# Slot tiles of a mixture-of-experts stage: tokens transposed by a DMA transfer instead of by TensorE, on one Trainium2 core

**Profile.** One profiled execution on the slowest core, in us unless ns is written; L12 is line 12 of the kernel. 1 busy time (PEld: TensorE's weight loads), 2 busy tenths in 40 slices (PEclk: granted clock), 3 DMA queues, 4 the chain that ended last, 5 costly groups with the idle time before them and its releaser, 6 DMA issues.

```text
span 582.0 us, 11876 instructions
## 1 busy us (share of the span) xinstructions
PE 504.0 (87%) x3522; PEld 304.7 (52%) x3523; DVE 348.0 (60%) x819; ACT 188.1 (32%) x333; POOL 309.2 (53%) x341
## 2 busy tenths in 40 slices
PE   3979788797988879897784999999999999999990
PEld 2445344454545445464442666666666666666650
DVE  2688968688586768878480444454454454454440
ACT  2565526446463555655220111111111111111110
POOL 1033665646657464676342365656556566566561
PEclk9989889899998989999997999999999999999995
DMA  7992447547454865545332155455445445445442
GB/s 261 414 339 75 134 127 149 187 58 231 95 125 163 143 190 84 189 88 189 71 93 73 40 87 94 73 80 94 78 77 90 85 75 88 89 72 89 91 73 37
DMA packets 35384, 71.14 MB, mean 122 GB/s; under 512 B 10592, under 2 KB 10848, under 8 KB 34848
## 3 DMA queue, kind: packets, MB, share of 16 engines
q0 software_dynamic: 9920, 21.01, 20.6%
q1 hardware_dynamic: 20688, 31.73, 16.7%
q10 hardware_dynamic: 4752, 18.09, 13.9%
HBM read 47.31 MB, written 23.50 MB: 122 GB/s over the span
## 4 chain that ended last, share of the span: by engine, by line
DMA 38%; DVE 25%; PE 14%; issue 12%; SPq 3%; ACT 2%; POOLq 1%; POOL 1%; another core or an unknown queue 1%; DVEq 0%; ACTq 0%
DMA out<-rows,add_rows 28%; DVE rows L1120 5%; DMA stage<-wsrc 5%; PE d_ps L1247 4%; PE g_ps L1223 3%; DMA meta<-meta_d 3%; PE u_ps L1223 2%; DVE wr L880 2%; DVE x_shift L898 2%; DMA meta_d<-slot_entry,slot_of 2%; SPq L341 2%; DVE act_t L811 1%; DVE act_h L802 1%; DVE act_h L805 1%
## 5 line engine op out<-in xcount | busy, mean ns | idle before, releaser
L811 DVE COPY act_t<-ht_ps 128x768 f16<-128x768 f16 x71 | 39.3, 554 | 101.6 <-PE ht_ps L1240 91.5
L520 POOL DMA_INDIRECT out<-rows,add_rows x39 | 62.6, 1605 | 66.0 <-DVE rows L1120 56.5
L1247 PE MATMUL d_ps<-ws,act_t 128*128 128x512 f16 x288 | 78.6, 425 | 15.9 <-DVE act_t L811 15.9
L642 ACT ACTIVATE act_hl<-act_h 128x352 f16<-128x352 f32 x71 | 35.2, 496 | 175.7 <-DVE act_h L805 175.7
L399 POOL TENSOR_TENSOR act_hl<-act_h,act_hl 128x352 f16<-128x352 f32 x71 | 62.0, 874 | 49.2 <-ACT act_hl L642 48.5
L1247 PE MATMUL d_ps<-wr,act_t 128*128 x351 | 82.1, 379 | 1.0 <-DVE act_t L811 1.0
L1223 PE MATMUL u_ps<-wr,slots_t 128*128 x468 | 82.6, 313 | 0.0
L394 POOL TENSOR_TENSOR wr<-stage,wr 128x1088 f32 (+1 forms) x28 | 63.1, 2254 | 33.2 <-ACT wr L632 33.1
L1223 PE MATMUL g_ps<-wr,slots_t 128*128 x468 | 76.2, 313 | 0.0
L637 ACT ACTIVATE act_h<-g_ps 128x352 f32<-128x352 f32 x71 | 32.5, 458 | 129.0 <-PE g_ps L1223 116.5
L1223 PE MATMUL g_ps<-ws,ring 128*128 128x352 f16 x384 | 64.5, 319 | 4.8 <-DVE act_h L805 4.8
(11 more groups left out here) (172 smaller groups left out, 673.4 us busy)
## 6 DMA issues: line engine op xcount, KB each, us to landing
stage<-wsrc ACTq DMA_DIRECT2D x32, 544.0 KB, 5.0
wr<-wsrc SPq DMA_DIRECT2D x4, 1088.0 KB, 15.5
wr<-xT SPq DMA_DIRECT2D x4, 1024.0 KB, 16.3
wr<-x SPq DMA_DIRECT2D x8, 512.0 KB, 4.8
x_d<-wr SPq DMA_DIRECT2D x16, 256.0 KB, 5.1
rows<-x_d SPq DMA_DIRECT2D x16, 256.0 KB
out<-rows SPq DMA_DIRECT2D x15, 256.0 KB, 3.6
hid_d<-wr SPq DMA_DIRECT2D x9, 256.0 KB, 4.4
```

The lines of the kernel that those rows point to most:

```text
L520: pool.indirect_dma_start(out=out, out_offset=bass.IndirectOffsetOnAxis(add_rows[:, 1 - r:2 - r], 0), in_=rows[:, 1 - r, :], in_offset=Non ...
L642: act.activation(act_hl[:, p, 0, 0:F], act_h[:, p, :], ACT.Copy).then_inc(hidden_high, 1)
L811: dve.tensor_copy(act_t[:, p, :, :, :], ht_v).then_inc(hidden_left, 1)
L1247: mm = pe.matmul(d_ps[:, :], act_t[:, p, a, c, :], w[:, b, DOWN + c * H:DOWN + (c + 1) * H], start=(first and c == 0 and i == 0), stop=(la ...
```

**Old kernel.**

| what | before |
|---|---|
| time, median of 3 (lowest to highest) | 590.43 us (589.14 to 591.04) |
| profiled execution: span | 582.0 us |
| TensorE matmul busy | 504.0 us (87%) |
| VectorE busy | 348.0 us (60%) |
| GpSimd busy | 309.2 us (53%) |
| ScalarE busy | 188.1 us (32%) |
| TensorE, 400 to 440 us of the span | 40.00 of 40.00 us busy |
| DMA share and rate, 400 to 440 us | 0.48, 85 GB/s |
| chain that ended last: largest line | DMA of the indirect add, 28% |

**Reference program.**

```python
x = x + tanh(g_xattn[0]) * xattn(layernorm(x), ctx_512, ...)
h = layernorm(x)
# ffn(h): h is (T, H), T = 2048, H = 512, E = 8, K = 2, F = 352
scores = softmax(h @ gate_weight.T)
topk_w, topk_idx = top_k(scores, K)
topk_w = topk_w / (sum(topk_w, axis=-1, keepdims=True) + 1e-20)
cw = zeros((T, E)).at[arange(T)[:, None], topk_idx].add(topk_w)
g = silu(einsum('th,efh->tef', h, w_gate)) * einsum('th,efh->tef', h, w_up)
expert_out = einsum('tef,ehf->teh', g, w_down)
y = einsum('te,teh->th', cw, expert_out) + swiglu(h, sw_gate, sw_up, sw_down)
x = x + tanh(g_ffn[0]) * y
```

**Modification.** TensorE no longer transposes the gathered tokens of a slot tile, and VectorE no longer copies them out of PSUM. SyncE issues a transposing DMA from the gathered tokens to `slots_t` (`turn_slot`), once the tile's gather has landed and the up product two tiles back is done; GpSimd's next gather into the same buffer waits for that transfer. SyncE's loads of lists run two tiles ahead of these transfers. The scaled rows have four buffers (in the space of `stage`) instead of two, so VectorE waits for the add four tiles back rather than two. The subtraction for the low half of the activation moves from GpSimd to VectorE, where it stands ahead of the scaling of the rows.

```diff
--- before.py
+++ after.py
@@ -94,6 +94,7 @@
         act_hl = sb("act_hl", [P, 2, 2, FP], fp16)
         act_t = sb("act_t", [P, 2, 2, FC, P], fp16)
         rows = sb("rows", [P, 2, H], fp32)
+        slot_rows = stage[:, :, :].rearrange("p c n -> p (c n)")[:, 0:4 * H].rearrange("p (q d) -> p q d", q=4)
 
         gathered = ring[:, 0, :, :, :, :].rearrange("p t s c n -> p t s (c n)")
         halves = [halves0, halves1]
@@ -200,6 +201,7 @@
         cleared, slots_scattered, rows_added = sem("cleared"), sem("slots_scattered"), sem("rows_added")
         meta_loaded = [sem(f"meta_loaded{r}") for r in range(2)]
         slots_gathered = [sem(f"slots_gathered{r}") for r in range(2)]
+        slots_turned = [sem(f"slots_turned{r}") for r in range(2)]
 
         kv_ready, kv_transposed, xkv_ready = sem("kv_ready"), sem("kv_transposed"), sem("xkv_ready")
         first_xkv_ready, sims_ready = sem("first_xkv_ready"), sem("sims_ready")
@@ -258,6 +260,15 @@
                 step(2 * k + 1, 1)
                 step(2 * k + 2, 0)
             step(SLOT_TILES, 1)
+
+        def row_steps(eng, step):
+
+            for s in range(3):
+                step(s, s % 2, (s - 1) % 4)
+            with eng.Fori(0, (SLOT_TILES - 3) // 4) as k:
+                for i in range(4):
+                    step(4 * k + (3 + i), (3 + i) % 2, (2 + i) % 4)
+            step(SLOT_TILES, 1, (SLOT_TILES - 1) % 4)
 
         UNITS_SHARED = NTILE * SHARED_UNITS
 
@@ -338,6 +349,7 @@
             def load_meta(s, r):
                 if not (isinstance(s, int) and s < 2):
                     sp.wait_ge(meta_loaded[r], 16 * (s // 2) if isinstance(s, int) else 8 * (s - r))
+                    sp.sem_inc(sp_held, 1)
                 row = sp.value_load(tile_row[0:1, ds(s, 1)], min_val=0, max_val=META_ROWS - P)
                 sp.dma_start(meta[:, ds(s, 1), :].rearrange("p a k -> p (a k)"), meta_d[ds(row, P), :])\
                   .then_inc(meta_loaded[r], 16)
@@ -354,11 +366,29 @@
             load_meta(0, 0)
             load_meta(1, 1)
             store_out(NPAIR - 1, 0)
-            with sp.Fori(1, TABLE // 2) as k:
+            def turn_slot(s, r):
+
+                sp.wait_ge(slots_gathered[r], 16 * (s // 2 + 1) if isinstance(s, int) else 8 * (s - r) + 16)
+                sp.sem_inc(sp_held, 1)
+                if isinstance(s, int) and s == 0:
+                    sp.wait_ge(tokens_transposed, NTILE)
+                if not (isinstance(s, int) and s < 2):
+                    sp.wait_ge(up_ready, UNITS_SHARED + s - 1)
+                sp.sem_inc(sp_held, 1)
+                sp.dma_start_transpose(slots_t[:, r, :, :, :].rearrange("p s c n -> p (s c) n"),
+                                       gathered[:, r, :, :].rearrange("p s d -> p (s d)")).then_inc(slots_turned[r], 16)
+
+            load_meta(2, 0)
+            load_meta(3, 1)
+            turn_slot(0, 0)
+            turn_slot(1, 1)
+            with sp.Fori(2, (TABLE - 3) // 2 + 1) as k:
                 load_meta(2 * k, 0)
+                turn_slot(2 * k - 2, 0)
                 load_meta(2 * k + 1, 1)
-            if TABLE % 2:
-                load_meta(TABLE - 1, 0)
+                turn_slot(2 * k - 1, 1)
+            load_meta(TABLE - 1, 0)
+            turn_slot(SLOT_TILES - 1, 0)
             sp.wait_ge(out_stored[0], 16 * NPAIR)
             sp.wait_ge(out_stored[1], 16 * NPAIR)
             sp.wait_ge(rows_added, 16 * SLOT_TILES)
@@ -471,7 +501,7 @@
                 pool.wait_ge(meta_loaded[r], 16 * (s // 2 + 1) if isinstance(s, int) else 8 * (s - r) + 16)
                 if not (isinstance(s, int) and s < 2):
 
-                    pool.wait_ge(tokens_transposed, NTILE + s - 1)
+                    pool.wait_ge(slots_turned[r], 16 * (s // 2) if isinstance(s, int) else 8 * (s - r))
                 pool.tensor_copy(gather_rows[:, r:r + 1], meta[:, ds(s, 1), 0:1].rearrange("p a k -> p (a k)"))\
                     .then_inc(gather_rows_ready, 1)
                 pool.wait_ge(gather_rows_ready, s + 1)
@@ -499,11 +529,10 @@
             hidden_low_half(U + 4, 1)
             gather(1, 1)
 
-            def slot_step(s, r):
+            def slot_step(s, r, q):
 
                 if not (isinstance(s, int) and s == SLOT_TILES):
                     gather(s + 2, r)
-                    hidden_low_half(UNITS_SHARED + s, r)
                 if not (isinstance(s, int) and s == 0):
                     pool.tensor_copy(add_rows[:, 1 - r:2 - r], meta[:, ds(s - 1, 1), 0:1].rearrange("p a k -> p (a k)"))\
                         .then_inc(add_rows_ready, 1)
@@ -519,9 +548,9 @@
                     pool.sem_inc(pool_held, 1)
                     pool.indirect_dma_start(
                         out=out, out_offset=bass.IndirectOffsetOnAxis(add_rows[:, 1 - r:2 - r], 0),
-                        in_=rows[:, 1 - r, :], in_offset=None, compute_op=ALU.add).then_inc(rows_added, 16)
-
-            slot_steps(pool, slot_step)
+                        in_=slot_rows[:, q, :], in_offset=None, compute_op=ALU.add).then_inc(rows_added, 16)
+
+            row_steps(pool, slot_step)
 
         @block.scalar
         def _(act):
@@ -1095,42 +1124,44 @@
             hidden_out(U + 3, 0)
             mlp_hidden(U + 4, 1)
 
-            def slot_tokens_out(s, r):
-
-                dve.wait_ge(tokens_transposed, NTILE + s + 1)
-                dve.tensor_copy(slots_t[:, r, :, :, :], xt_ps[:, :, :, :]).then_inc(tokens_left, 1)
-
-            def slot_step(s, r):
+            def slot_low(U, p):
+
+                dve.wait_ge(hidden_high, U + 1)
+                dve.tensor_tensor(act_hl[:, p, 1, 0:F], act_h[:, p, :], act_hl[:, p, 0, 0:F], ALU.subtract)\
+                   .then_inc(hidden_low, 1)
+
+            def slot_step(s, r, q):
                 U = UNITS_SHARED + s
                 hidden_out(U - 1, 1 - r)
                 if not (isinstance(s, int) and s == SLOT_TILES):
-                    slot_tokens_out(s + 1, 1 - r)
                     mlp_hidden(U, r)
+                    slot_low(U, r)
                 if isinstance(s, int) and s == 0:
                     shared_out(NPAIR - 1, 1)
                     return
 
                 dve.wait_ge(down_ready, U)
 
-                if isinstance(s, int) and s < 3:
-                    dve.wait_ge(out_stored[s - 1], 16 * NPAIR)
-                else:
-                    dve.wait_ge(rows_added, 16 * (s - 2))
+                if not (isinstance(s, int) and s < 5):
+                    dve.wait_ge(rows_added, 16 * (s - 4))
                 w = meta[:, ds(s - 1, 1), 1:2].rearrange("p a k -> p (a k)").bitcast(fp32)
-                dve.tensor_scalar(rows[:, 1 - r, :], d_ps[:, :], w, ffn_gate[:, 0:1], ALU.mult, ALU.mult)\
+                dve.tensor_scalar(slot_rows[:, q, :], d_ps[:, :], w, ffn_gate[:, 0:1], ALU.mult, ALU.mult)\
                    .then_inc(rows_ready, 1)
 
-            slot_tokens_out(0, 0)
             head = chain["n"]
             for s in range(3):
-                slot_step(s, s % 2)
+                slot_step(s, s % 2, (s - 1) % 4)
             assert chain["n"] == head + 3
-            with dve.Fori(1, SLOT_TILES // 2) as k:
-                chain["base"], chain["n"] = head + 3 + (k - 1) * 2, 0
-                slot_step(2 * k + 1, 1)
-                slot_step(2 * k + 2, 0)
-            chain["base"], chain["n"] = 0, head + 3 + (SLOT_TILES // 2 - 1) * 2
-            slot_step(SLOT_TILES, 1)
+            for i in range(4):
+                chain["n"] = head + 3 + i
+                slot_step(3 + i, (3 + i) % 2, (2 + i) % 4)
+            with dve.Fori(1, (SLOT_TILES - 3) // 4) as k:
+                chain["base"], chain["n"] = head + 3 + k * 4, 0
+                for i in range(4):
+                    slot_step(4 * k + (3 + i), (3 + i) % 2, (2 + i) % 4)
+                assert chain["n"] == 4
+            chain["base"], chain["n"] = 0, head + SLOT_TILES
+            slot_step(SLOT_TILES, 1, (SLOT_TILES - 1) % 4)
 
         @block.tensor
         def _(pe):
@@ -1331,20 +1362,13 @@
                 e = pe.value_load(tile_expert[0:1, ds(s, 1)], min_val=0, max_val=E - 1)
                 return wr[:, ds(e, 1), :, :].rearrange("p a s n -> p (a s) n")
 
-            def slot_tokens(s, r):
-                pe.wait_ge(slots_gathered[r], 16 * (s // 2 + 1) if isinstance(s, int) else 8 * (s - r) + 16)
-
-                pe.wait_ge(tokens_left, NTILE + s)
-                transpose_tokens(gathered[:, r, :, :])
-
-
             unit(NPAIR, 0, 0, lambda: pair_tokens(NPAIR - 1, 0), lambda: pair_tokens(NPAIR - 1, 1))
             router_logits(NPAIR - 1, 1)
             unit(NPAIR, 0, 1)
             router_ranks(NPAIR - 1)
             unit(NPAIR, 0, 2)
             unit(NPAIR, 0, 3)
-            unit(NPAIR + 1, 1, 0, None, lambda: slot_tokens(0, 0))
+            unit(NPAIR + 1, 1, 0)
 
             pe.wait_ge(tables_ready, 1)
             pe.wait_ge(quarter_low, EXPERT_CHUNKS - QUARTERS)
@@ -1355,13 +1379,12 @@
```

(3 more changed lines are left out.)

**After the run.** The kernel now needs 3.1% more time.

The changed kernel takes 607.25 us (603.08 to 613.02) where the kernel before took 589.78 us (589.08 to 591.04) beside it: a ratio of 1.031 (95% interval 1.026 to 1.037). Run again on another chip it took 606.92 us, a ratio of 1.043 (1.031 to 1.055). The chip is at times in a slower state: the medians in us hold all executions, the ratios only those outside that state, so the two can differ.

What follows compares the result with a forecast made beforehand. The prediction took TensorE to bound the kernel before, and the late gather plus transposing transfer to bound the changed one: 590.4 us less 17.6 saved, plus 5 for longer steps and 4 at the start, about 600 us (575 to 634).

Steps and rivals of the forecast that it cites:

- 5 us for longer steps: Slot stage: steps of 6.45 us, bound by the late gather and transfer, add 38 x 0.14 = 5 us.
- 4 us for the start: First slot tile: it waits for the transposing transfer in place of a transpose and a copy, costing 4 us.
- TensorE's saving of 0.45 us per step: Slot stage: eight token transposes leave TensorE, a TensorE-bound step becomes 5.86 us, and 39 x 0.45 = 17.6 us go.
- The transfer's time, put at 5.3 us: Transposing transfer of slot tokens: estimated at 5.3 us, 3.6 to 7 possible, from plain 256 KB stores plus add traffic.
- The gather's landing: Slot-token gather: issued 4.9 us after a gate product began, landing some 7.6 us after that start, when DMA falls silent.
- The step as half of the gather's 7.6 us and the transfer's time together: Slot stage: tile needed two steps after the gate product's start, so a late transfer T makes the step (7.6 + T) / 2.
- The prediction's 6.45 us: Slot stage: forecast step with the transfer at 5.3 us, against 5.86 us if TensorE were the bound.
- The low half and the row buffers: Low half fits VectorE's idle time before the scaled rows; extra row buffers remove no wait TensorE feels; no time counted.
- The other side: Slot stage: with the transfer at or under 4.1 us TensorE stays the bound, about 577 us; chance of faster 0.36.

**Why the prediction was right, and where its sum was off.**

The prediction was 600 us (575 to 634), slower with a chance of 0.54; measured were 607.25 us and a ratio of 1.031. Its direction and its cause were right. Its nearness to the time is in part luck: it added 5 us for longer steps where the trace has 19 us, and 4 us for the start where it has about 1 us.

**The main cause, as predicted.** The transposes left TensorE, but the tokens got one more transfer, at the end of a path that was already late: GpSimd issues the gather only behind the add of earlier rows. TensorE now waits 38.8 us for transposing transfers, 28.3 us of it after the first slot tile, where it had not waited before. With nothing changed but the gather issued before that add, the same kernel took 0.980 of the time of the kernel before (0.970 to 0.989) instead of 1.031 on the chip of the first comparison, and TensorE's wait for the transfers fell from 15.8 to 0.5 us in 140.

**TensorE's saving of 0.45 us per step: right.** Steps that wait for nothing last 5.86 to 5.87 us instead of 6.30.

**The transfer's time, put at 5.3 us: right, but not for its reason.** Where the gate product waited for it, it started a median of 5.31 us behind the transfer's issue. The prediction had taken the time of plain stores of this size, 3.6 and 4.4 us, and added some for the traffic of the next add. But a plain copy at the same place, beside the same adds, landed in 2.3 us, and the transposing transfer in 4.6 us (with the adds apart): it is the transposing form that is slow. That the sum came out right is luck.

**The gather's landing, put 2.7 us behind its issue: too short.** This is the term that made the forecast step too small. The prediction took the moment at which the DMA engines fell silent for the landing. With the transposes back on TensorE the gather lands in 3.6 us; beside the transfers its tokens could be passed on only 4.34 us after its issue (median).

**The step as half of the gather's 7.6 us and the transfer's time together: the wrong loop.** The prediction counted from a gate product to the one two tiles on, as if the scaled rows always followed the first by the same time. But when that gate product waits, the rows, which need only the down product ahead of it, don't wait with it. In the trace the rows start 6.05 to 6.32 us behind the gate product of the step before in 33 of 35 tiles, but from 2.98 us ahead of the next one to 0.45 us behind it. So the loop begins one gate product earlier: 6.30 us to the rows, 0.81 for them, 0.94 to the add, 2.63 to the gather, 4.34 to the transfer and 5.31 to the gate product (medians), 20.3 us. These carry the kernel three tiles on: 6.8 us a step, where the prediction's formula with the same measured parts gives 7.1 us. Measured were 6.82 us. The steps are uneven, such as 5.87, 5.87 and 8.92 us, but three together have a median of 20.48 us. The waits of adds for adds are in the loop too, and are small: they bring the 0.94 us to 1.22 in the mean. Twice a gate product that had waited ran near TensorE's lower clock level and took 1.4 us more, 2.8 us in all, for which the prediction had no term. The prediction's 6.45 us came from a gather too fast and a loop of too few tiles, two errors that partly cancel. The path is read from the waits in the program and from the trace; the one run that was to measure the loop's length, a delay put into it, did not change the time measurably, while the gather and the transfer came sooner by about as much, so the loop's length is argued and not shown by a run.

**The start, put at 4 us: too much.** From the first gather to the first gate product it took 7.36 us, and 7.90 before. What was lost was 1.5 us in the first step, 0.9 us in all. The first gate product took 3.70 us instead of 1.95, at a granted clock of 0.50 (1.2 GHz), after TensorE had been idle for 10.51 us. The stretch with its length, the busy times, the clock, DMA share and GB/s:

```profile
320.70:324.40 3.70, 3.70 (x13) 2.00 (x14) 0.00 (x0) 0.00 (x0) 1.83 (x4) 0.50 0.61 142
```

In the kernel before, it was the last shared down product, just ahead of the first gate product, that ran at that level (3.81 us instead of 2.10, granted clock 0.52), after 7.54 us of idle time and the first transposes.

**The low half and the row buffers, put at nothing: right.** With TensorE transposing and both of these parts in place the ratio was 1.001 (0.997 to 1.006).

**The other side, a transfer under 4.1 us, for which the prediction had 577 us:** it was worth less by itself. With a plain copy of the same bytes, which landed in 2.3 us, the kernel took 0.997 of the time before, with steps of 6.19 us and not 5.86. What holds them there is open; the loop, shorter by the copy, comes to about that (6.17 us a step), and the adds, each of which waits for the one before, follow each other at the same pace. The 577 us would be a ratio of 0.977: the kernel with the gather ahead of the add came near it (0.980), with the transposing transfer in place.

**What to carry to other kernels.**

When work moves from a saturated engine to a DMA transfer, put the transfer into the loop of waits before counting the saving, and follow the loop until it returns to the same instruction; how many tiles it carries the kernel on decides what a late transfer costs per tile. An in-order queue that issues a prefetch behind a wait for a result makes the prefetch as late as the result: issue the prefetch first. Here that one exchange turned a ratio of 1.031 into 0.980 (each beside the kernel before on its own chip).

**What the runs showed of the hardware that I had not expected.**

The transposing transfer of 256 KB from SBUF to SBUF went as about 1,050 packets of some 250 bytes (24,598 packets of the hardware queue in 140 us, less 21 lists at a packet for each of their 128 rows, over 21 transfers), a plain copy of the same bytes as some 156; SyncE's issue took 1.25 us, the plain one 0.47 us; and issue to landing was 4.6 us (with the adds apart) against 2.3 us. The Trainium skill, DMA: Bandwidth & Descriptors, section Latency and other measured facts, gives 261 GB/s as the effective rate of a DMA transpose with a non-contiguous middle dimension, measured in one kernel; by that figure 256 KB would be an estimate of 1.0 us. The trace here has 256 KB in 4.6 us, 57 GB/s, but with issue and landing included and other transfers beside it; no run here shows the rate by itself.

Transfers that share the DMA engines slow each other well before the engines are full in the mean: at a mean DMA share of 0.68 (0.48 before; single slices reach nine tenths) the adds land in 5.6 instead of 4.8 us, and the gathers in 4.2 instead of the 3.6 us that they took with the transposes on TensorE. A GpSimd delay of 0.75 us between the add and the gather cost nothing measurable: the add then landed 0.6 us sooner, the gather's tokens were passed on 0.55 us sooner, and the transfer came 0.3 us sooner. That the delay kept the transfers out of each other's way is likely, but was not tested.
